# Bias sums spread by VectorE transposes and added by GpSimd, in a kernel of two conditional layers

### What does this kernel compute?

```python
# x: (32, 64, 256) f32; each batch has a category (of 64) and a subject (of 8)
x = x + einsum('bli,bio->blo', x, W0[category]) + b0[category][:, None, :]
x = x + einsum('bnh,boh->bno', x, W1[subject]) + b1[subject][:, None, :]
```

### Which lines change?

The sums b0 + b1 are gathered once by a one-hot matmul, into PSUM rows laid out by parity of the batch (even batches in partitions 0 to 63, odd in 64 to 127, repeated for each block of 32 partitions). One VectorE transpose of 32 by 32 blocks turns them to columns (`sum_cols`). For each duo, `spread_sums` transposes these columns again, each repeated 32 times, into `out_all`, so that every partition of a pair holds its batch's sums. GpSimd adds x1 to them in place (`add_x1`), and `copy_out` adds the product to that in place of x1. The bf16 parts, their matmuls and ScalarE's `cut_bias` are gone. Declarations and semaphores are left out below.

```diff
@@ -204,6 +200,16 @@
             pool.wait_ge(index_ready, 1)
             nc.gpsimd.iota(row_index[C:TABLE, :], pattern=[[0, 1]], base=0, channel_multiplier=1,
                            allow_small_or_imprecise_dtypes=True).then_inc(index_ready, 1)
+
+            def add_x1(pair):
+                pool.wait_ge(sums_spread, pair // 2 + 1)
+                pool.wait_ge(x1_ready, pair + 1)
+                nc.gpsimd.tensor_tensor(out_all[:, pair, :], out_all[:, pair, :],
+                                        x1_ring[:, pair % 8, :], ALU.add).then_inc(rest_ready, 1)
+
+            for pair in range(PAIRS):
+                add_x1(pair)
+
         @block.scalar
         def _(act):
             def copy_xT(j):
...
@@ -216,13 +222,6 @@
                 nc.scalar.activation(w1_T[:, s].rearrange("p k (o m) -> p k m o", m=K),
                                      ps_prod1[s % 4][:, :].rearrange("p (k m o) -> p k m o", k=K, m=K),
                                      COPY).then_inc(w1_by_act, 1)
-
-            def cut_bias(part):
-                if part:
-                    act.wait_ge(bias_rest, part)
-                else:
-                    act.wait_ge(bias_gathered, 1)
-                nc.scalar.activation(bias_parts[:, :], ps_bias, COPY).then_inc(bias_cut, 1)
 
             def subjects(quad):
                 _, subs = nc.values_load_multi_w_load_instructions(
...
@@ -249,10 +248,7 @@
 
             copy_xT(0)
             copy_w1T(0)
-            cut_bias(0)
             copy_w1T(2)
-            cut_bias(1)
-            cut_bias(2)
             copy_w1T(4)
             copy_w1T(6)
             act.wait_ge(w1_by_act, 4)
...
@@ -318,35 +314,33 @@
 
             def copy_out(pair):
                 dve.wait_ge(prod1_done, pair + 1)
+                dve.wait_ge(rest_ready, pair + 1)
                 nc.vector.tensor_tensor(out_all[:, pair, :], prod1_bank(pair)[:, 0:D],
-                                        x1_ring[:, pair % 8, :], ALU.add).then_inc(out_ready, 1)
+                                        out_all[:, pair, :], ALU.add).then_inc(out_ready, 1)
+
+            def spread_sums(j):
+                nc.vector.transpose(
+                    out_all[:, 2 * j:2 * j + 2, :].rearrange("p u (c i) -> p u c i", i=BLOCK),
+                    sum_cols[:, :, 2 * j:2 * j + 2].rearrange("p c u -> p u c").unsqueeze(3)
+                    .to_broadcast([P, 2, BLOCKS, BLOCK])).then_inc(sums_spread, 1)
 
             nc.vector.memset(warm[:, :], 0.0).then_inc(warm_zeroed, 1)
             nc.vector.memset(ones_row[:, :], 1.0).then_inc(ones_ready, 1)
-            nc.vector.memset(keep_rest[0:B, :], 0.0)
-            nc.vector.memset(keep_rest[B:2 * B, 0:1], -1.0)
-            nc.vector.memset(keep_rest[B:2 * B, 1:2], 0.0)
-            nc.vector.memset(keep_rest[2 * B:3 * B, :], -1.0).then_inc(keep_rest_ready, 1)
-            dve.wait_ge(identity_ready, 1)
-            dve.wait_ge(keep_rest_ready, 1)
-            for part in range(PARTS - 1):
-                nc.vector.tensor_scalar(take_off[:, part, :], identity[0:PARTS * B, 0:PARTS * B],
-                                        keep_rest[:, part:part + 1], None, ALU.mult
-                                        ).then_inc(take_off_ready, 1)
             dve.wait_ge(ids_loaded, 16)
             nc.vector.tensor_copy(ids_float[:, :, :], id_rows[:, :, :]).then_inc(ids_floated, 1)
-            for part in range(PARTS):
-                rows = slice(part * B, (part + 1) * B)
-                nc.vector.tensor_copy(batch_hot[rows, :], identity[rows, rows]).then_inc(batch_hot_ready, 1)
             first_subs = first_subjects()
             dve.wait_ge(index_ready, 2)
             dve.wait_ge(ids_spread, 1)
-            nc.vector.tensor_scalar(hot[:, :, :], ps_ids.unsqueeze(1).to_broadcast([TABLE, PARTS, B]),
-                                    row_index[:, 0:1], None, ALU.is_equal).then_inc(hot_ready, 1)
+            nc.vector.tensor_scalar(hot[:, :, :, :], ps_ids.rearrange("r (e h) -> r h e", h=2).unsqueeze(2)
+                                    .to_broadcast([TABLE, 2, 4, PAIRS]), row_index[:, 0:1], None, ALU.is_equal).then_inc(hot_ready, 1)
             copy_w1T(1)
             dve.wait_ge(bias_gathered, 1)
             nc.vector.tensor_copy(b0_cols[:, :, :], ps_b0).then_inc(b0_ready, 1)
+            nc.vector.transpose(sum_cols[:, :, :], ps_sums.rearrange("p (c i) -> p c i", i=BLOCK)
+                                ).then_inc(sums_turned, 1)
             copy_w1T(3)
+            dve.wait_ge(sums_turned, 1)
+            spread_sums(0)
             add_x(0)
             copy_w1T(5)
             dve.wait_ge(b0_ready, 1)
...
@@ -363,18 +357,22 @@
             add_x(3)
             copy_out(1)
             copy_x1T(1)
+            spread_sums(1)
             for j in range(2, WIDE_FROM // 2):
                 add_x(2 * j)
                 add_x(2 * j + 1)
                 copy_out(2 * j - 2)
                 copy_out(2 * j - 1)
                 copy_x1T(j)
+                spread_sums(j)
             for pair in range(WIDE_FROM, WIDE_FROM + 4):
                 add_x(pair)
             copy_out(WIDE_FROM - 2)
             copy_out(WIDE_FROM - 1)
             copy_x1T(DUOS - 4)
             copy_x1T(DUOS - 3)
+            for j in range(DUOS - 4, DUOS):
+                spread_sums(j)
             for pair in range(PAIRS - 4, PAIRS):
                 add_x(pair)
             for pair in range(PAIRS - 8, PAIRS - 5):
...
@@ -439,25 +437,14 @@
                     pe.wait_ge(w1_picked_dve, pair + 1)
                 if pair >= 4:
                     pe.wait_ge(out_ready, pair - 3 if pair < WIDE_FROM - 2 else pair - 1)
-                for h in range(2):
-                    half = slice(h * L, (h + 1) * L)
-                    b = 2 * pair + h
-                    nc.tensor.matmul(prod1_bank(pair)[half, 0:D],
-                                     batch_hot[:, b:b + 1].to_broadcast([PARTS * B, L]),
-                                     bias_parts[:, :], start=True, stop=False)
                 for k in range(K):
                     for h in range(2):
                         half = slice(h * L, (h + 1) * L)
                         last = nc.tensor.matmul(prod1_bank(pair)[half, 0:D],
                                                 x1T_ring[:, j % 4, k, u, half],
                                                 w1_ring[:, (2 * pair + h) % 8, k, :],
-                                                start=False, stop=(k == K - 1))
+                                                start=(k == 0), stop=(k == K - 1))
                 last.then_inc(prod1_done, 1)
-
-            def take_part_off(part):
-                pe.wait_ge(bias_cut, part + 1)
-                nc.tensor.matmul(ps_bias, take_off[:, part, :], bias_parts[:, :], start=False, stop=True,
-                                 skip_group_check=True).then_inc(bias_rest, 1)
 
             def keep_warm(n):
                 for _ in range(n):
...
@@ -477,28 +464,23 @@
             keep_warm(1)
             pe.wait_ge(tables_loaded, 16)
             pe.wait_ge(hot_ready, 1)
-            nc.tensor.matmul(ps_bias, hot[:, :, :].rearrange("r a b -> r (a b)"), tables[:, :],
+            nc.tensor.matmul(ps_sums, hot[:, :, :, :].rearrange("r h a e -> r (h a e)"), tables[:, :],
                              start=True, stop=True)
             for k in range(K):
                 last = nc.tensor.matmul(ps_b0[:, k, :], tables[0:C, k * P:(k + 1) * P],
-                                        hot[0:C, 0, :], start=True, stop=True)
+                                        hot[0:C, :, 0, :].rearrange("r h e -> r e h"), start=True, stop=True)
             last.then_inc(bias_gathered, 1)
             for s in range(2, 4):
                 transpose_w1(s)
-            pe.wait_ge(take_off_ready, PARTS - 1)
-            take_part_off(0)
             multiply_w0(0)
-            take_part_off(1)
             for s in range(4, 6):
                 transpose_w1(s)
             pe.wait_ge(b0_ready, 1)
             transpose_x1([0])
             for s in range(6, S):
                 transpose_w1(s)
-            pe.wait_ge(bias_cut, PARTS)
             multiply_w0(1)
             transpose_x(1)
-            pe.wait_ge(batch_hot_ready, PARTS)
             multiply_w1(0)
             transpose_x1([1])
             transpose_x(2)
```

More of the change, by code:

```diff
@@ L38, in two_conditional_layers @@
     DUOS = PAIRS // 2
-    PARTS = 3
+    BLOCK = 32
+    BLOCKS = D // BLOCK
     TABLE = tables_in.shape[0]
     W1_LOAD = 2
-    assert 2 * L == P and D == K * P and K == 2 and B == 32 and S == 8 and TABLE <= P
+    assert 2 * L == P and D == K * P and K == 2 and B == 32 and S == 8 and TABLE <= P and PAIRS == BLOCK // 2
     x_pairs = x.rearrange("(j h) l d -> j (h l) d", h=2)
@@ L62, in two_conditional_layers @@
         row_index = sbuf("row_index", [TABLE, 1])
-        hot = sbuf("hot", [TABLE, PARTS, B])
+        hot = sbuf("hot", [TABLE, 2, 4, PAIRS])
```

(11 more changed lines are left out.)

### Where does the old version spend its time?

One profiled execution on the slowest core, in us unless ns is written; L12 is line 12 of the kernel. 1 busy time (PEld: TensorE's weight loads), 2 busy tenths in 40 slices (PEclk: granted clock), 3 DMA queues, 4 the chain that ended last, 5 costly groups with the idle time before them and its releaser, 6 DMA issues.

```text
span 53.4 us, 1192 instructions
## 1 busy us (share of the span) xinstructions
PE 49.3 (92%) x413; PEld 34.0 (64%) x413; DVE 24.3 (46%) x61; ACT 25.9 (49%) x47; POOL 1.0 (2%) x8
## 2 busy tenths in 40 slices
PE   2999999997999999999999999999999999999900
PEld 1767878585657667666665866659766676676500
DVE  2700251648815346354463733633665344945330
ACT  0730445474479973817654491057920089570000
POOL 4300000000000000000000000000000000000000
PEclk9999999999999999999999999999999999999999
DMA  0499999999999999999999999999930001405342
GB/s 0 82 335 348 350 359 384 410 383 377 369 377 370 382 380 386 367 369 380 380 375 387 371 374 384 387 384 381 368 114 12 12 0 49 147 0 196 123 172 98
DMA packets 10168, 14.84 MB, mean 278 GB/s; under 512 B 866, under 2 KB 5042, under 8 KB 10162
## 3 DMA queue, kind: packets, MB, share of 16 engines
q1 hardware_dynamic: 10064, 14.68, 77.5%
q10 hardware_dynamic: 98, 0.08, 0.6%
HBM read 12.67 MB, written 2.10 MB: 277 GB/s over the span
## 4 chain that ended last, share of the span: by engine, by line
PE 70%; DMA 13%; SPq 9%; issue 2%; DVE 1%
PE ps_prod L420 26%; PE ps_prod L451 26%; DMA w_all<-in_w 13%; PE ps_xT L396 6%; PE ps_x1T L430 6%; PE ps_prod L445 4%; SPq L149 3%; SPq L160 3%; PE ps_prod L430 2%; SPq L152 1%; PE ps_prod L396 1%; SPq L143 1%; DVE out_all L321 1%
## 5 line engine op out<-in xcount | busy, mean ns | idle before, releaser
L238 ACT ACTIVATE w_ring<-w_T 128x512 f32 x30 | 16.9, 624 | 11.1 <-PE ps_prod L451 10.4
L451 PE MATMUL ps_prod<-w_ring,x1T_ring 128*64 128x256 f32 x128 | 16.0, 378 | 0.0
L420 PE MATMUL ps_prod<-w_all,xT_ring 128*64 128x256 f32 x128 | 15.4, 384 | 0.4 <-DMA w_all<-in_w 0.4
L420 PEld LDWEIGHTS ps_prod<-w_all,xT_ring 128*64 128x64 f32 x128 | 8.5, 136 | 5.1 <-issue 1.5
L451 PEld LDWEIGHTS ps_prod<-w_ring,x1T_ring 128*64 128x64 f32 x128 | 8.6, 136 | 3.7
L321 DVE TENSOR_TENSOR out_all<-ps_prod,x_ring 128x256 f32<-128x256 f32 x16 | 6.8, 424 | 8.0 <-PE ps_prod L451 8.0
L300 DVE TENSOR_TENSOR x_ring<-ps_prod,x_all 128x256 f32<-128x256 f32 x16 | 6.8, 424 | 7.7 <-PE ps_prod L420 7.7
L211 ACT ACTIVATE xT_ring<-ps_xT 128x512 f32<-128x512 f32 x7 | 4.2, 597 | 6.0 <-PE ps_xT L396 6.0
L396 PE MATMUL ps_xT<-identity,x_all 128*128 128x128 f32 x28 | 5.1, 309 | 0.0
L464 PE MATMUL ps_prod<-warm 128*128 128x256 bf16 x17 | 3.9, 411 | 1.1 <-DVE warm L324 1.1
L396 PEld LDWEIGHTS ps_xT<-identity,x_all 128*128 128x128 f32 x28 | 4.2, 209 | 0.8 <-DMA x_all<-in_x 0.4
(11 more groups left out here) (39 smaller groups left out, 15.6 us busy)
## 6 DMA issues: line engine op xcount, KB each, us to landing
w_all<-in_w SPq DMA_DIRECT2D x32, 256.0 KB, 8.4
x_all<-in_x SPq DMA_DIRECT2D x8, 256.0 KB, 8.4
w_nat<-in_w SPq DMA_DIRECT2D x4, 512.0 KB, 6.1
out<-out_all SPq DMA_DIRECT2D x7, 256.0 KB, 4.1
out<-out_all SPq DMA_DIRECT2D x2, 128.0 KB, 1.7
tables<-in_tables ACTq DMA_DIRECT2D x1, 80.0 KB, 2.9
id_rows<-in_ids ACTq DMA_DIRECT2D x1, 0.2 KB
```

The lines of the kernel that those rows point to most:

```text
L238: last = nc.scalar.activation(w1_ring[:, b % 8].rearrange("p k o -> p (k o)"), w1_T[:, bass.ds(subs[b % 8], 1)].rearrange("p a k o -> p (a ...
L420: last = nc.tensor.matmul(ps_prod0[pair % 2][half, 0:D], xT_ring[:, j % 2, k, u, half], w0_all[:, 2 * pair + h, k, :], start=(k == 0), sto ...
L451: last = nc.tensor.matmul(prod1_bank(pair)[half, 0:D], x1T_ring[:, j % 4, k, u, half], w1_ring[:, (2 * pair + h) % 8, k, :], start=False, ...
```

### How fast was the old version?

| | |
|---|---|
| median of three runs | 55.08 us (54.89 to 55.41) |
| profiled execution | 55.18 us, span 53.4 us |
| PE busy | 49.3 us (92%) |
| DVE busy | 24.3 us (46%), 61 instructions |
| ACT busy | 25.9 us (49%) |
| POOL busy | 1.0 us (2%), 8 instructions |
| granted TensorE clock | full in every slice |
| DMA | 14.84 MB, busy from about 2 to 38 us |

### What happened to the run time?

Slower: a run takes 1.3% more time than it did.

The changed kernel takes 55.67 us (median; 55.25 to 56.16), the kernel before 55.16 us with 22 runs of each. The medians lie 0.9% apart; the ratio is 1.0126, with a 95% interval of 1.0093 to 1.0158, because it counts only the executions within 1.5% of each kernel's fastest, which leaves out half of those of the kernel before. TensorE has less to do, and the kernel is about 1% slower.

A forecast was written before the change was run, and what follows sets the result against it. The prediction took TensorE to bound the kernel from about 13 us to the last store. It summed 55.1 - 2.0 (bias matmuls) + 2.0 (stall) + 0.1 (GpSimd's adds) = 55.2 us, range 54.2 to 56.7 us.

The forecast's parts named there:

- TensorE is the limit from 13 us on: From about 13 us to the last store, the chain of waits runs through TensorE's matmuls almost alone.
- The take-off matmuls: Two matmuls before the wait for a weight transfer ending at 13 us; their removal was counted as nothing.
- Their removal is worth 2.0 us: Bias matmuls of line 445, 3.8% of 53.4 us: taking them off TensorE saves about 2.0 us, half before 38 us.
- The 0.11 us of a pair in mid-stream: Bias matmuls of line 445 on TensorE: priced at 0.11 us for a pair of batches.
- Four late transposes stall TensorE ahead of pair 14: Spreads 4 to 7, between copy_x1T(5) and add_x(12), make TensorE wait 4T - 0.49 us, 2.0 us at T 0.62 us.
- The 0.49: Microseconds subtracted from four transpose times in the stall before pair 14, with TensorE taken as free at 40.00 us.
- The transpose could run at the plain copy's 0.38 us: Strongest way to faster: VectorE transposes at 0.38 us each, a stall of 1.0 us and a time of 54.2 us.
- Spreads 0 to 3: Early VectorE transposes, placed where VectorE idles 0.81 us in each round; claimed to cost little.
- GpSimd's adds have several microseconds before their copy_out: Adds on GpSimd, unpriced, with slack before copy_out; given 0.1 us for VectorE operations they may disturb.
- a change within 1%: Outcome for the whole kernel's time: within 1% of the kernel before, chance 0.42.
- slower by over 1%: Outcome for the whole kernel's time: more than 1% slower than the kernel before, chance 0.35.

### Why the prediction named the right mechanism and sized one term too high

The main cause of the measured outcome: the change takes about 1.7 us of bias matmuls off TensorE, and gives 2.1 us back in one place, 1.86 us as a hole in TensorE's work and 0.22 us as a slower restart behind it, because four 128x512 transposes stand in VectorE's program ahead of the add that empties the PSUM bank TensorE needs next. The kernel goes from 55.16 to 55.67 us, ratio 1.0126 (1.0093 to 1.0158). Shown by experiment: with the same work but all transposes in earlier idle stretches of VectorE the kernel took 53.5 us, ratio 0.970; with two of the four moved, 54.6 us, ratio 0.988.

- *TensorE is the limit from 13 us on.* Right for the kernel before: with its bias matmuls simply left out, it took 53.69 us, ratio 0.971, and the chain stayed on TensorE. The changed kernel leaves TensorE for VectorE between 36.9 and 41.1 us, which is the forecast's own stall. The take-off matmuls, counted at nothing, were worth nothing: the first product behind the transfer of weights started at 13.22 us, against 13.21.
- *Their removal is worth 2.0 us, the 3.8% that the chain of waits gives to their line.* This is the step that was mis-sized. They were worth 1.73 us: 0.86 us before 37 us and 0.87 us after the hole, by the chains of waits of the two kernels; leaving them out alone moved the last copy_out by 1.69 us. The chain had put 0.23 us on them where they came first behind transposes, and part of that is paid by whichever matmuls come first there: with the bias matmuls pair 0 took 0.23 + 0.86 = 1.09 us, without them 1.01 us. The 0.11 us of a pair in mid-stream, which the forecast also had, was the honest price: 1.76 us for sixteen. That half of the saving comes before the late transposes and half after was right.
- *Four late transposes stall TensorE ahead of pair 14, whose bank the delayed add_x(12) empties, by 4T - 0.49 us, 2.0 us with T, the time of one transpose, at 0.62.* Right, and close: TensorE waited 1.86 us. T was the step from one transpose to the next, 0.60 us in the chain (38.23 to 40.63 us for four), not the 0.69 us that a row gives for one. The 0.49 took TensorE as free 1.80 us after pair 12 starts, half the time of four pairs; it was free after 1.88. And the forecast left out that TensorE restarts slower: the two pairs behind the hole took 1.95 us in place of 1.73.
- *The transpose could run at the plain copy's 0.38 us, for 54.2 us.* It did not: a transpose took 0.60 us from one to the next. The 0.38 us was itself misread, as half of a row of 0.76 us that holds two copies: each lasts 0.42 us, and they start 0.34 us apart. The Trainium skill, Vector Engine (DVE) Microarchitecture Reference, section 3.8, says that the transpose is "Pipelined to sustain one element per cycle per lane". The trace agrees as to a steady rate: from the 128x256 transpose at 0.44 us to the 128x512 one at 0.69 us lie 0.25 us for 256 more columns, about 1 ns each, though the shorter one reads PSUM.
- *Spreads 0 to 3, in the idle stretches of the rounds, cost little.* Right: the transposes of duos 1 to 3 fit in ahead of the next add_x, which still waited 0.19 us for TensorE's product. That of duo 0 stands at 9.97 us, not in a round, where the chain waits for weights until 13 us.
- *GpSimd's adds have several microseconds before their copy_out and get 0.1 us.* They cost nothing that can be seen: with them left out the kernel took 55.62 us. But the margin was thinner than said: the adds of pairs 2 and 4 ended only 1.1 us before their copy_out. One add took 0.73 us where VectorE takes 0.42 us for an add of this shape with one operand in PSUM. The Trainium skill, GPSIMD Engine Reference, section 3.1, has a GpSimd add at 1.96 times VectorE's time for 2048 elements; here, at 256, it was 1.7 times.

The likeliest time was 55.2 us; the sum with the measured terms is 55.16 - 1.73 + 1.86 + 0.22 = 55.5 us. The forecast had a change within 1% as likelier (0.42) than slower by over 1% (0.35); the ratio of 1.0126 is the latter, with an interval that reaches into the former. What is left to 55.67 us may lie in the stores behind the last copy_out: the profiled execution of the changed kernel ended 2.5 us behind that copy, those of the kernel before and of the four experiments 2.1 us. No run isolated this, and it stays open.

### What carries over to other kernels?

Work moved off the busiest engine is paid for by its place in the order of the engine that takes it. Before adding operations to an idle engine, look for the one in its program behind which a buffer comes free, and count how much later it will run; an average busy share of 46% hid that the one stretch chosen had 0.17 us of idle time. Work that needs only early data, as these transposes do, can be spread over idle stretches one at a time. And price a group of matmuls by what a round lasts with and without them, not by their share of the chain, where they may carry a cost that passes to the matmuls behind them.

### What did the runs show of the hardware?

A transpose on VectorE with each source column repeated 32 times ran at one column in about 1 ns, with no penalty for the repetition to be seen. Back to back, four of 0.67 to 0.70 us each took 2.48 us, 0.60 us from one to the next, so one overlaps the next by nearly 0.1 us. Sixteen GpSimd adds, all operands in SBUF, changed none of the VectorE durations compared: with and without them a transpose took 690 ns, add_x 418 and 419 ns, and copy_out 424 ns, though only one copy_out ran beside an add. Those VectorE instructions read at most one operand from SBUF; none with two was run beside them. A hole of 1.9 us in TensorE's work left the granted clock at full, but the sixteen instructions behind it took 0.22 us longer than the same ones in a full stream (1.95 us against 1.73).
